# FFN weights laid out by the host, cast by GpSimd's DMA queue inside the FFN stage

**Trace summary.** One profiled execution on the slowest core, in us unless ns is written; L12 is line 12 of the kernel. 1 busy time (PEld: TensorE's weight loads), 2 busy tenths in 40 slices (PEclk: granted clock), 3 DMA queues, 4 the chain that ended last, 5 costly groups with the idle time before them and its releaser, 6 DMA issues. The chain is left out here.

```text
span 2769.2 us, 33970 instructions; the slowest of 8 cores (2744.3 to 2769.2 us)
## 1 busy us (share of the span) xinstructions
PE 2201.2 (79%) x9479; PEld 950.3 (34%) x9479; DVE 970.4 (35%) x2369; ACT 1172.5 (42%) x1938; POOL 209.4 (8%) x225
## 2 busy tenths in 40 slices
PE   3456989989999999999723666678888889888897
PEld 2232434444444343443311222233333333333332
DVE  2233212121212121201133333345555655565554
ACT  3354131313232222211143111167677776677764
POOL 1100000000000000000000222300110001100011
PEclk9999999999999999999956999976675666665665
DMA  8883434242424242324270000031122111121110
GB/s 158 162 153 125 136 107 137 99 145 92 142 94 137 99 138 105 130 78 136 80 170 23 0 1 1 1 92 46 46 59 79 46 47 46 54 84 46 46 46 31
DMA packets 74484, 236.53 MB, mean 85 GB/s; under 512 B 10434, under 2 KB 10435, under 8 KB 74052
## 3 DMA queue, kind: packets, MB, share of 16 engines
q1 hardware_dynamic: 50324, 172.52, 18.1%
q0 software_dynamic: 15024, 28.28, 6.9%
q10 hardware_dynamic: 8960, 33.56, 4.1%
HBM read 214.24 MB, written 46.14 MB: 94 GB/s over the span
## 5 line engine op out<-in xcount | busy, mean ns | idle before, releaser
L291 PE MATMUL ps_gu<-xn_fm,wgut 128*128 128x512 bf16 x1536 | 369.9, 384 | 80.7 <-DVE h_sb L356 39.3
L356 DVE TENSOR_TENSOR h_sb<-ps_gu,silu_g 128x512 bf16<-128x512 f32 x192 | 131.3, 691 | 565.0 <-ACT silu_g L387 565.0
L294 PE MATMUL ps_gu<-xn_fm,wgut 128*128 128x512 bf16 x1344 | 324.6, 382 | 0.0
L387 ACT ACTIVATE silu_g<-ps_gu,zbias 128x512 bf16<-128x512 f32 x192 | 130.2, 687 | 451.7 <-PE ps_gu L296 451.4
L890 ACT ACTIVATE pe_sb<-ps_s,ubias 128x512 bf16<-128x512 f32 x512 | 319.8, 673 | 3.2
L776 PE MATMUL ps_a<-pe_sb,v_tm 128*65 128x256 bf16 (+1 forms) x512 | 187.7, 373 | 98.1 <-ACT rz_sb L902 94.9
L899 ACT ACTIVATE rz_sb<-ps_a,zbias 1x512 f32<-1x512 f32 x256 | 173.4, 677 | 215.0 <-PE ps_a L778 178.4
L833 DVE CAST asb_e<-ps_a 64x512 bf16<-64x512 f32 x256 | 176.1, 688 | 162.7 <-PE ps_a L778 161.1
L291 PEld LDWEIGHTS ps_gu<-xn_fm,wgut 128*128 128x128 bf16 x1536 | 140.7, 98 | 261.2 <-issue 120.7
L902 ACT ACTIVATE rz_sb<-rz_sb,zbias 1x512 bf16<-1x512 f32 x256 | 183.9, 718 | 24.3 <-ACT rz_sb L899 0.7
L778 PE MATMUL ps_a<-pe_sb,v_tm 128*65 128x256 bf16 (+1 forms) x512 | 193.9, 385 | 0.0
(11 more groups left out here) (129 smaller groups left out, 2755.5 us busy)
## 6 DMA issues: line engine op xcount, KB each, us to landing
wgut<-scr_gu SPq DMA_DIRECT2D x192, 512.0 KB, 3.4
xc<-x_ffn SPq DMA_DIRECT2D x32, 512.0 KB, 4.5
scr_g<-g_stage ACTq DMA_DIRECT2D x32, 512.0 KB, 2.6
g_tm<-scr_g ACTq DMA_DIRECT2D x16, 1024.0 KB, 7.7
x_win<-x_ffn SPq DMA_DIRECT2D x16, 1024.0 KB, 10.9
out<-o_stage SPq DMA_DIRECT2D x16, 1024.0 KB, 8.7
scr_gu<-stag SPq DMA_DIRECT2D x48, 256.0 KB, 5.2
xa_f<-x_attn SPq DMA_DIRECT2D x17, 512.0 KB, 5.4
```

The source lines that it names most:

```text
L291: e.matmul(ps_gu[par][:], wt[:, k, :], fm[:, k, :], start=(k == 0), stop=(k == 7))
L294: e.matmul(ps_gu[2 + par][:], wt[:, 8 + k, :], fm[:, k, :], start=(k == 0), stop=False)
L356: e.tensor_tensor(h_sb[:, m, :], ps_gu[2 + m % 2][:], silu_g[m % 2][:], ALU.mult).then_inc(s_h, 1)
```

**Starting point.**

| | before |
|---|---|
| runs, us | 2799.52, 2917.58, 2768.89 |
| profiled execution, us | 2770.76 |
| its span, us | 2769.2 |
| spans of the 8 cores, us | 2744.3 to 2769.2 |
| TensorE busy | 2201.2 us (79%), 9479 instructions |
| ScalarE busy | 1172.5 us (42%) |
| VectorE busy | 970.4 us (35%) |
| GpSimd busy | 209.4 us (8%) |
| DMA moved | 236.53 MB |

**Computes.**

```python
xn = _layernorm(x)
s  = attention(xn)                       # windowed differential attention, then @ Wout + bout
wg, wu, wd = w_gate / 127, w_up / 127, w_down / 127   # int32 in, (3072,1024), (3072,1024), (1024,3072)
gate = einsum('bsd,hd->bsh', xn, wg)
up   = einsum('bsd,hd->bsh', xn, wu)
ffn  = einsum('bsh,dh->bsd', silu(gate) * up, wd)
x    = x + s * silu(ffn)
```

**Patch.** The host lays out the gate and up matrices as the tiles that `scr_gu` held (one 512 KB bf16 tile in 128 rows for each of the 24 steps), and transposes the down matrix; both are still int32. The prep stage is gone. In the ffn stage GpSimd's queue first loads the identity and then, for each of 24 steps, casts a gate/up tile from HBM to `scr_gu` in HBM and a slice of the down matrix to SBUF. SyncE waits in the first group for the tile of each step before it loads it to `wgut`, and TensorE waits for all 24 down slices before the first down product. The small constants are now set in the ffn stage.

```diff
-    wg_i = ap("wg_i", [HID, E], I32, "ExternalInput")
-    wu_i = ap("wu_i", [HID, E], I32, "ExternalInput")
-    wd_i = ap("wd_i", [E, HID], I32, "ExternalInput")
+    wgu_i = ap("wgu_i", [24 * 128, 2048], I32, "ExternalInput")
+    wd_i = ap("wd_i", [HID, E], I32, "ExternalInput")
...
-            with nc.Block("prep") as blk:
...
             with nc.Block("ffn") as blk:
 
+                @blk.gpsimd
+                def _(e):
+                    e.dma_start(out=ident_sb[:], in_=iden).then_inc(s_iden, 16)
+                    for m in range(24):
+                        e.dma_start(out=scr_gu[m * 128:(m + 1) * 128, :],
+                                    in_=wgu_i[m * 128:(m + 1) * 128, :]).then_inc(s_cv[m], 16)
+                        e.dma_start(out=wdT_sb3[:, m, :],
+                                    in_=wd_i[m * 128:(m + 1) * 128, :]).then_inc(s_wd, 16)
+
                 @blk.sync
                 def _(e):
-                    e.wait_ge(s_ws[0], 16 * 24)
-                    e.wait_ge(s_ws[1], 16 * 24)
...
+                            if grp == 0:
+                                e.wait_ge(s_cv[m], 16)
                             e.dma_start(out=wgut[m % 2][:],
                                         in_=scr_gu[m * 128:(m + 1) * 128, :]).then_inc(s_w[m % 2], 16)
...
+                    e.wait_ge(s_iden, 16)
                     for t2 in range(0, 32, 2):
                         transposes(0, t2)
...
                             elif tt == 0:
+                                if grp == 0:
+                                    e.wait_ge(s_wd, 16 * 24)
                                 if grp > 0:
                                     e.wait_ge(s_g, grp * 4 - 1)
...
+    tiles = lambda w: w.reshape(24, 128, 8, 128).transpose(0, 3, 2, 1).reshape(24 * 128, 1024)
+    wgu = np.ascontiguousarray(np.concatenate([tiles(wg), tiles(wu)], axis=1))
+    wdt = np.ascontiguousarray(wd.T)
```

More of the change, by code:

```diff
@@ L104, in build_nc @@
         s_iden = mksem("s_iden")
[L105 to L109, removed]
+        s_cv = [mksem(f"s_cv{i}") for i in range(24)]
+        s_wd = mksem("s_wd")
         c01 = ctx.enter_context(ExitStack())
@@ L342, in evac @@
                                           ps_xt[g % 2][:]).then_inc(s_xv, 1)
+                    e.memset(ubias[:], -U_SHIFT)
+                    e.memset(zbias[:], 0.0)
+                    e.memset(epsb[:], EPS)
+                    e.memset(ones1[:], 1.0).then_inc(s_const, 1)
                     for cc in range(CPG):
@@ L375, in normalise @@
                                      scale=ab_scale[:, ch:ch + 1]).then_inc(s_xe, 1)
+                    e.wait_ge(s_const, 1)
                     for cc in range(CPG):
@@ L939, in make_in_maps @@
             wq1=wq1, wq2=wq2, wk1=wk1, wk2=wk2, wv=wv_, wout=wout_, bout=bout_,
-            lvec=lvec, wg_i=wg, wu_i=wu, wd_i=wd,
+            lvec=lvec, wgu_i=wgu, wd_i=wdt,
             tcos=cos, tsin=sin, paT=_PAT, pbT=_PBT, iden=iden,
```

**Outcome.** Faster: a run takes 4.1% less time than it did.

The kernel became faster: the ratio of the time after to the time before is 0.9594, 95% interval 0.9484 to 0.9703.

What follows compares the result with a forecast made beforehand. The first group was taken as DMA-bound: 5 us start, 136 + 50 us transfers, some 15 us gaps, then 45 us down product. Ending near 250 instead of 380 us cut 2769 to 2640, stated as 2650, range 2600 to 2715 us.

Steps and rivals of the forecast that it cites:

- the first group of 512 tokens becomes DMA-bound: First FFN group, run under the cast: DMA transfers set its pace, and it ends near 250 us instead of 380.
- the rest stays: Groups 2 to 8 of the FFN and attention were to stay as they are.
- 5 us of start: Start of the kernel, ahead of the transfers: 5 us.
- 136 us of cast: First group: the cast of the same 18.91 MB takes 136 us of all sixteen DMA engines, 56.6% of 240 us.
- 50 us of loads: First group: 23 tiles and three chunks took 40 us of the engines; with the first chunks some 50 us.
- 15 us for gaps and the last tile: First group, up to the end of gate and up: some 15 us beside start and transfers.
- saving from larger pieces: Cast: 768 KB pieces landed in 11.1 us against 6.1 us for 256 KB, so larger ones may save a little.
- the steps keep up: First group's gate and up runs under the cast and ends at about 205 us; the down product then takes 45 us.
- the sum: Start, transfers and gaps give about 205 us to the end of gate and up; the whole kernel comes to 2640 us.
- the rival that casts from HBM to HBM would not overlap with their neighbours: First group: 24 steps of three 6.1 us landings end at about 445 us, kernel at 2880 us; slower had chance 0.03.

**Why the prediction was right in direction and size, and what was mis-sized.**

It said 2650 us, within 2600 to 2715 us; the kernel took 2663 to 2665 us.

**The main cause.** The kernel gained because a stage of 204 us, which did nothing but load, transpose, copy and store weights, was replaced by a cast that needs the DMA engines for about 157 us alone, and because the start of the FFN runs under that cast. The first down product moved from 335.2 to 236.2 us, 99.0 us of the 107.5 us between the two profiled spans. Putting the parts back one by one splits it. With the new layout, but the cast as a stage of its own, the first down product started at 290.9 us, and the kernel's time was 0.9847 of before: 44.3 us come from the shorter stage alone. With the token loads, statistics and transposes under the cast, but no matmul step, it started at 269.4 us (0.9767): 21.5 us more. Letting the 24 gate and up steps run under the cast as well gives the last 33.2 us. (Between the means of the eight cores the three parts are 39, 22 and 35 us.) Why the old stage took some 44 us longer than the cast alone was not run apart. The trace of before shows its scratch stores with most of another 48 us on engines that were busy 0.86 of the time, and waits of all engines on one another.

**Right: the first group of 512 tokens becomes DMA-bound, and the rest stays.** The DMA engines were busy 0.97 to 0.99 of the first 200 us. The rest of the FFN took 1039 us, and 1040 us before. With 12.1 MB of the 18.9 MB of cast left out the first down product started at 147.5 us, so the volume of the cast is what holds the first group.

**Mis-sized: the transfers, the largest error.** The prediction added up 5 us of start, 136 us of cast, 50 us of loads and 15 us for gaps and the last tile, and so had gate and up end at about 205 us. The first down product came at 236.2 us. Up to there the DMA engines spent 148 us on the cast and 64 us on the loads, 212 us in place of 186, and were idle for 24 us, against the 20 us of start and gaps.

- The cast: 136 us were taken from the old stage's queue, but alone it took 157 us at 99.0%, beside the loads 148 us. No saving from larger pieces shows. The old stage cast all 18.9 MB into SBUF, 7.2 us a MB. With 23 of the 24 gate and up tiles left out, 6.85 MB, nearly all of it into SBUF, took 45 us (30.7% of 147 us), 6.6 us a MB; so the 12.1 MB of tiles that go from HBM to HBM take some 103 of the 148 us, 8.5 us a MB. This is an estimate, and no run tells whether the destination or the form of these transfers is the reason.
- The loads: the same 17.9 MB took 54 us in the kernel before, with no cast beside them, and 64 us here.

**Not foreseen: that the steps fall behind the cast.** The prediction let the steps keep up, so that only the last tile was left when the transfers ended. The cast ended at about 197 us, but only 15 of 24 steps had begun by then, and the first down product came 39 us later. A tile's load, beside the cast's packets, took 16.2 us to land (3.5 us in the first group of before), with two buffers only two loads were under way, and a step took about 10 us. With four buffers 19 steps had begun by 197 us and the first down product started at 223.2 us, 13.0 us earlier; there the DMA engines were busy for 217 of 223 us, so what is left is the transfers.

**Luck.** The stated 2650 us lie nearer to the measurement than the sum deserves. It put the end of gate and up 31 us too early. Some 8.5 us came back behind the first down product, in stages that the prediction held to be unchanged; that is less than the cores of one execution differ by. And 10 us had been added to the sum's 2640 us because runs spread upwards.

**Fell: the rival that casts from HBM to HBM would not overlap with their neighbours**, 24 steps of 18 us one after the other, and 2880 us in all. The 24 tiles and the down matrix were all cast by 197 us, with the DMA engines full.

**Not foreseen: the clock.** After most waits TensorE started on its lower level: the eight first matmuls of a step took 3.57 us in place of 1.89 us (granted clock 0.50 from 173 to 177 us). Nine of the first 15 steps took 5.2 to 6.5 us in place of 3.6 us, some 21 us in all (an estimate from the timeline). What this cost was not run apart; in this version it can hardly be more than the 24 us for which the DMA engines were idle. For the old stage, with TensorE busy for under half of the time, the profile shows a granted clock of 1.00. But it shows 1.00 also for the first eight matmuls behind that stage, which took 3.57 us, so the figure does not prove the upper level there. These are that stretch and those matmuls in the trace of before:

```profile
234.50:238.00 3.50, 3.42 (x9) 1.22 (x10) 1.69 (x5) 1.16 (x3) 0.00 (x0) 1.00 0.00 0
```

```profile
234.58 3.57 PE L291 MATMUL ps_gu<-xn_fm,wgut 128*128 128x512 bf16 x8 [0.48 <-DVE xn_fm L341]
```

**What to carry to other kernels.**

When a preparing stage is moved under the first round of work, three things should be priced apart: how long the preparation takes by itself on what binds it, how much of the fill hides under it, and what the first round wins when its own loads share the same engines. Here 101 us of steps won 33 us. With two buffers the loop waits for the landing of its loads (16.2 us in place of 3.5 us), the DMA engines were idle for 24 of 236 us, and nine steps of 24 were left after the cast. In that round more buffers win back at most the idle time, here 13 of the 24 us; beyond it only fewer bytes, or cheaper ones, help.

**What the hardware showed that was not expected.**

An int32 to bf16 cast of 18.87 MB (written), two thirds of it from HBM to HBM, kept all sixteen DMA engines at 99.0% for 157 us, 120 GB/s of written bytes. By an estimate from the run with most of the tiles left out, a MB from HBM to HBM cost 8.5 us of the engines and a MB into SBUF 6.6 us. With a full cast queue beside them, 512 KB loads landed after 16.2 us (median) with two under way and after 23.5 us with up to four, against 3.5 us in the first group of the kernel before; the engine time of the same 17.9 MB of loads rose only from 54 to 64 us.
